# The values' bias taken through the output product once a layer, and every operation in a new order

## The edit

The rows of a softmax sum to one, so a bias on the values adds the same row to every node's context. The new kernel leaves it out of the values and adds bv x Wf to the output bias once a layer: TensorE transposes the broadcast bias (`bvT`), ScalarE and VectorE split it (`bv_hi`, `bv_lo`), TensorE multiplies it by the output weights (`bv_o`), VectorE adds the result to the output bias (`bO`), which `xb` then uses. The values themselves are evicted by ScalarE (`m_val`).

```diff
@@ scalar @@
+            def m_val(n):
+                act.activation(v[:, n % 3, :], bank("v", n)[:, 0:D], ACT.Copy).then_inc(s["m_val"], 1)
+            def bv_hi(pair):
+                act.activation(cT_hi[:], chunks(bank("bvT", pair)), ACT.Copy).then_inc(s["bv_hi"], 1)
@@ vector @@
+            def bv_lo(pair):
+                dve.tensor_tensor(cT_lo[:], chunks(bank("bvT", pair)), cT_hi[:].bitcast(F32), ALU.subtract).then_inc(s["bv_lo"], 1)
-            def m_val(n):
-                dve.tensor_tensor(v[:, n % 3, :], bank("v", n)[:, 0:D], vec_row(4, n // B), ALU.add).then_inc(s["m_val"], 1)
+            def bO(pair):
+                dve.tensor_tensor(vec_row(0, pair), bank("bv_o", pair)[:, 0:D], vec_row(0, pair), ALU.add).then_inc(s["bO"], 1)
@@ tensor @@
+            def bvT(pair):
+                features(vec_row(4, pair), bank("bvT", pair)).then_inc(s["bvT"], 1)
+            def bv_o(pair):
+                nodes_times(bank("bv_o", pair)[:, 0:D], lambda j: cT_hi[:, j, :], lambda j: cT_lo[:, j, :], *region(1, pair), D).then_inc(s["bv_o"], 1)
```

`features` is three transposes, `nodes_times` nine matmuls. Two of the rows of vectors (the values' bias and the gate's bias) share one buffer between the pairs now:

```diff
-VEC_ROW = ((0, 1), (2, 3), (4, 5), (6, 7), (8, 9), (10, 11))
-VECS = 12
+VEC_ROW = ((0, 1), (2, 3), (4, 5), (6, 7), (8, 8), (9, 9))
+VECS = 10
```

Beside this the lists of all engines, the order of the loads and the whole table of banks are new. Of the 48 copies `gpt_copy`, ScalarE does 26 (24 before) and VectorE 22 (24). Of the weight splits, ScalarE rounds 21 pieces (19) and GpSimd 7 (9); VectorE takes the rests of 16 (18) and GpSimd of 12 (10). The first operations of TensorE, as an example (waits left out where they are for semaphores of x or m_h):

```diff
@@ tensor @@
             m_hT(1)
+            pe.wait_ge(s["lo_POOL"], 1)
             pe.wait_ge(s["m_lo"], 2)
             qk(0, 0)
-            pe.wait_ge(s["lo_POOL"], 1)
-            qk(2, 0)
-            pe.wait_ge(s["lo_DVE"], 4)
             qk(3, 0)
-            qk(1, 0)
-            pe.wait_ge(s["lo_DVE"], 5)
-            qk(4, 0)
+            pe.wait_ge(s["lo_DVE"], 3)
             qk(5, 0)
...
+            v_ps(0)
...
+            bvT(0)
...
             s_ps(0)
...
+            bv_o(0)
```

More of the change, by code:

```diff
@@ new lines, in _ @@
+            m_rstd(11)
+            pool.wait_ge(s["m_rstd"], 12)
+            m_shift(11)
+            pool.wait_ge(s["m_shift"], 12)
+            m_h(11)
+            pool.wait_ge(s["z_masked1"], 6)
+            mask_edges(7)
+            pool.wait_ge(w_in["h1"], 32)
+            pool.wait_ge(s["o_ps"], 8)
+            round_weights("h1", 1)
+            pool.wait_ge(w_in["h0"], 32)
+            round_weights("h0", 1)
+            pool.wait_ge(w_in["g1"], 32)
+            round_weights("g1", 1)
@@ new lines, in _ @@
+            gpt_copy(2, 0)
+            act.wait_ge(s["g_gadd"], 3)
+            g_gate(2)
+            act.wait_ge(s["gpt_ps1"], 1)
+            gpt_copy(1, 0)
+            act.wait_ge(s["z_masked0"], 2)
+            z_small(0, 1)
+            g_h(3)
+            act.wait_ge(s["z_masked2"], 2)
+            z_small(2, 1)
+            act.wait_ge(s["gc_ps"], 1)
+            gc_copy(0)
+            act.wait_ge(s["s_max"], 5)
+            s_exp(4)
+            act.wait_ge(s["h_ps"], 3)
+            g_th(2)
@@ new lines, in _ @@
+            act.wait_ge(s["pv_norm"], 1)
+            y_exp(0)
+            act.wait_ge(s["v"], 5)
+            m_val(4)
+            act.wait_ge(s["z_masked1"], 2)
+            z_small(1, 1)
+            z_exp(0, 1)
+            act.wait_ge(s["v"], 6)
+            m_val(5)
+            act.wait_ge(s["pt_ps"], 5)
+            pt_copy(4)
+            act.wait_ge(s["g_hT"], 4)
+            g_hi(3)
+            z_exp(2, 1)
+            act.wait_ge(s["c_ps"], 5)
+            round_cT(4)
+            z_exp(1, 1)
@@ L1146, in _ @@
+            act.wait_ge(s["s_max"], 6)
+            s_exp(5)
             act.wait_ge(s["m_hT"], 7)
@@ L1241, in _ @@
             g_th(4)
+            act.wait_ge(s["gpt_ps2"], 4)
+            gpt_copy(2, 3)
+            act.wait_ge(s["g_gadd"], 5)
+            g_gate(4)
+            act.wait_ge(s["v"], 7)
+            m_val(6)
+            act.wait_ge(s["z_max1"], 4)
+            z_exp(1, 3)
+            act.wait_ge(s["pt_ps"], 7)
+            pt_copy(6)
+            act.wait_ge(s["z_max0"], 4)
+            z_exp(0, 3)
+            act.wait_ge(s["v"], 8)
+            m_val(7)
+            act.wait_ge(s["g_shift"], 6)
@@ new lines, in _ @@
+            z_small(2, 4)
+            act.wait_ge(s["qk"], 26)
+            qe(3, 4)
+            act.wait_ge(s["z_max0"], 5)
+            z_exp(0, 4)
+            act.wait_ge(s["g_shift"], 7)
+            g_h(6)
+            act.wait_ge(s["qk"], 28)
+            qe(1, 4)
+            qe(2, 4)
+            act.wait_ge(s["z_masked1"], 5)
+            z_small(1, 4)
+            act.wait_ge(s["qk"], 29)
+            qe(5, 4)
+            act.wait_ge(s["sdT_ps"], 6)
+            g_sdT(5)
+            act.wait_ge(s["z_max2"], 5)
@@ new lines, in _ @@
+            z_small(1, 5)
+            act.wait_ge(s["pv_rden"], 5)
+            z_exp(0, 5)
+            act.wait_ge(s["o_ps"], 8)
+            bv_hi(1)
+            act.wait_ge(s["z_max2"], 6)
+            z_exp(2, 5)
+            act.wait_ge(s["h_ps"], 7)
+            g_th(6)
+            act.wait_ge(s["z_max1"], 6)
+            z_exp(1, 5)
+            gc_copy(4)
+            act.wait_ge(s["m_hT"], 11)
+            m_hi(10)
+            act.wait_ge(s["gpt_ps2"], 6)
+            gpt_copy(2, 5)
@@ L1410, in _ @@
             pt_copy(10)
+            act.wait_ge(s["g_gadd"], 9)
+            g_gate(8)
+            act.wait_ge(s["gc_ps"], 8)
+            gc_copy(7)
+            act.wait_ge(s["c_ps"], 11)
+            round_cT(10)
+            act.wait_ge(s["s_max"], 12)
+            s_exp(11)
+            act.wait_ge(s["sdT_ps"], 9)
+            g_sdT(8)
+            m_hi(12)
+            g_th(9)
+            act.wait_ge(s["pt_ps"], 12)
+            pt_copy(11)
+            act.wait_ge(s["x2"], 7)
+            act.wait_ge(s["pv_norm"], 8)
@@ new lines, in _ @@
+            act.wait_ge(s["v"], 13)
+            m_val(12)
+            round_cT(11)
+            act.wait_ge(s["qk"], 37)
+            qe(3, 6)
+            act.wait_ge(s["z_masked1"], 9)
+            z_small(1, 8)
+            z_exp(2, 8)
+            act.wait_ge(s["qk"], 39)
+            qe(5, 6)
+            act.wait_ge(s["g_gadd"], 10)
+            g_gate(9)
+            act.wait_ge(s["z_max1"], 9)
+            z_exp(1, 8)
+            act.wait_ge(s["qk"], 41)
+            qe(4, 6)
+            qe(1, 6)
@@ new lines, in _ @@
+            act.wait_ge(s["m_hT"], 16)
+            m_hi(15)
+            y_exp(8)
+            m_val(13)
+            g_gate(10)
+            act.wait_ge(s["gc_ps"], 10)
+            gc_copy(9)
+            act.wait_ge(s["sdT_ps"], 11)
+            g_sdT(10)
+            g_th(11)
+            act.wait_ge(s["qk"], 43)
+            qe(4, 7)
+            act.wait_ge(s["pt_ps"], 13)
+            pt_copy(12)
+            act.wait_ge(s["z_masked0"], 11)
+            z_small(0, 10)
+            act.wait_ge(s["x2"], 9)
@@ new lines, in _ @@
+            y_exp(9)
+            act.wait_ge(s["c_ps"], 13)
+            round_cT(12)
+            act.wait_ge(s["s_max"], 14)
+            s_exp(13)
+            act.wait_ge(s["qk"], 44)
+            qe(1, 7)
+            act.wait_ge(s["z_masked2"], 11)
+            z_small(2, 10)
+            z_exp(0, 10)
+            act.wait_ge(s["qk"], 46)
+            qe(2, 7)
+            act.wait_ge(s["qk"], 47)
+            qe(3, 7)
+            act.wait_ge(s["z_masked1"], 11)
+            z_small(1, 10)
@@ new lines, in _ @@
+            act.wait_ge(s["z_max2"], 11)
+            z_exp(2, 10)
+            qe(0, 7)
+            act.wait_ge(s["sdT_ps"], 12)
+            g_sdT(11)
+            act.wait_ge(s["z_max1"], 11)
+            z_exp(1, 10)
+            act.wait_ge(s["gpt_ps0"], 11)
+            gpt_copy(0, 10)
+            qe(5, 7)
+            act.wait_ge(s["z_masked2"], 12)
+            z_small(2, 11)
+            act.wait_ge(s["g_gadd"], 12)
+            g_gate(11)
+            act.wait_ge(s["v"], 15)
+            m_val(14)
@@ L2157, in _ @@
-            g_rest1(4)
+            dve.wait_ge(s["d"], 3)
+            mixed(2)
+            dve.wait_ge(s["o_ps"], 7)
+            attended(6)
+            dve.wait_ge(s["g_sdT"], 5)
+            g_sdR(4)
+            dve.wait_ge(s["x1"], 7)
+            g_stats(6)
+            dve.wait_ge(s["x2"], 3)
+            m_stats(10)
+            dve.wait_ge(s["m_stats"], 11)
+            m_mv(10)
+            dve.wait_ge(s["gcT_ps"], 4)
+            pv_norm(3)
+            dve.wait_ge(s["m_hi"], 10)
@@ L2315, in _ @@
             pv_norm(5)
-            z_max(0, 6)
-            dve.wait_ge(s["x2"], 5)
-            m_stats(12)
-            dve.wait_ge(s["g_sdT"], 8)
-            g_sdR(7)
+            dve.wait_ge(s["s_ps"], 10)
+            s_max(9)
+            dve.wait_ge(s["g_hi"], 8)
+            g_lo(7)
+            dve.wait_ge(s["g_sdT"], 7)
+            g_sdR(6)
+            rest_cT(8)
+            dve.wait_ge(s["y_exp"], 6)
+            elu_plus(5)
+            dve.wait_ge(s["z_ps1"], 7)
+            z_masked(1, 6)
             dve.wait_ge(s["z_ps2"], 7)
             z_masked(2, 6)
-            dve.wait_ge(s["y_exp"], 6)
-            elu_plus(5)
-            m_val(10)
+            z_masked(0, 6)
```

(240 more changed lines are left out.)

3534 lines of the change are left out of this document (1514 added, 2020 removed), and 50 rows, old and new, of tables (BANKS, s).

## What the kernel has to compute

```python
h = jnp.maximum(_layernorm(x, axis=-1), 0.0)
x = x + attention(h, adj)      # layers 0 and 2
h = jnp.maximum(_layernorm(x, axis=-1), 0.0)
x = x + graph_attention(h, adj)  # layers 1 and 3

# attention
q = _heads(seq_inputs @ Wq + bq)
k = _heads(seq_inputs @ Wk + bk)
v = _heads(seq_inputs @ Wv + bv)
scores = jnp.einsum('bhqd,bhkd->bhqk', q, k) / np.sqrt(HEAD_SIZE)
bias = jnp.where(graph_mask, 0.0, NEG)[:, None]
probs = jax.nn.softmax(scores + bias, axis=-1)
ctx = jnp.einsum('bhqk,bhkd->bhqd', probs, v)
return ctx @ Wf + bf

# graph attention
h = jnp.einsum('bnd,ade->bane', feat_in, W)
th = jnp.tanh(h)
attn = attn_src + jnp.swapaxes(attn_dst, 2, 3)   # th @ w_src, th @ w_dst
attn = jnp.where(attn >= 0, attn, LEAKY_ALPHA * attn)
attn = jnp.where(mask, jnp.float32(-999.0), attn)
attn = jax.nn.softmax(attn, axis=-1)
feat_out = jax.nn.elu(jnp.einsum('banm,bame->bane', attn, h) + b)
gate = jax.nn.sigmoid(feat_in @ H_w.T + H_b)
return gate * feat_out + (1.0 - gate) * feat_in
```

## The kernel as it stood

| | |
|---|---|
| time, median of 3 runs | 325.13 us (324.86 to 325.54) |
| time of the profiled execution | 325.09 us |
| its span, slowest core | 322.9 us (cores 320.3 to 322.9) |
| granted TensorE clock, mean of each core | 0.930 to 0.954 |
| TensorE busy | 283.5 us, 88% |
| VectorE busy | 277.3 us, 86% |
| ScalarE busy | 255.4 us, 79% |
| GpSimd busy | 196.0 us, 61% |
| chain that ended last | TensorE 65%, VectorE 18%, ScalarE 8%, GpSimd 4% |

### One profiled run, no edit

How to read it: one execution, slowest core, us unless ns; L and a number is a source line. 1 busy time by engine, 2 the same in 40 slices (tenths; PEclk the granted TensorE clock), 3 DMA queues, 4 the chain that set the end, 5 groups by cost and what they waited for, 6 DMA issues and landing times.

```text
span 322.9 us, 7362 instructions; the slowest of 8 cores (320.3 to 322.9 us)
## 1 busy us (share of the span) xinstructions
PE 283.5 (88%) x2492; PEld 245.9 (76%) x2492; DVE 277.3 (86%) x1037; ACT 255.4 (79%) x876; POOL 196.0 (61%) x303
## 2 busy tenths in 40 slices
PE   3799999998999697998999799999999987796571
PEld 3699989997988587886798589898889766574440
DVE  3679796899999989989999998898789999979952
ACT  2476868499989975896997995698998999979871
POOL 4567999515765967885853589844344645645332
PEclk9799999999999977999999999999999999959555
DMA  6996665000000011000000000000000000000001
GB/s 150 254 246 159 186 156 174 2 1 2 1 2 1 2 38 39 0 3 1 2 2 1 3 0 2 0 4 0 2 2 0 28 24 2 24 3 25 24 24 49
DMA packets 16740, 13.24 MB, mean 41 GB/s; under 512 B 2240, under 2 KB 16704, under 8 KB 16704
## 3 DMA queue, kind: packets, MB, share of 16 engines
q1 hardware_dynamic: 16704, 12.79, 14.8%
HBM read 11.21 MB, written 1.57 MB: 40 GB/s over the span
## 4 chain that ended last, share of the span: by engine, by line
PE 65%; DVE 18%; ACT 8%; POOL 4%; DMA 1%; issue 1%; SPq 1%; POOLq 0%; DVEq 0%; ACTq 0%
PE psum L2791 29%; PE psum L2812 12%; PE psum L2866 5%; PE psum L2784 4%; PE psum L2831 4%; ACT LG L999 3%; PE psum L2839 3%; PE psum L2872 3%; DVE LG L1787 2%; PE psum L2822 2%; PE psum L2862 2%; DVE LA L1737 2%; DMA cols<-b_cols 1%; DVE PTG L1791 1%; DVE LA L1726 1%
## 5 line engine op out<-in xcount | busy, mean ns | idle before, releaser
L999 ACT ACTIVATE LG<-LG,neg_max 128x128 f32<-128x128 f32 x192 | 74.6, 395 | 3.8 <-DVE neg_max L1787 3.5
L1787 DVE CUSTOM_DVE_ANT_0 LG<-psum,LG 128x128 f32<-128x128 f32 x192 | 43.2, 283 | 0.1
L378 POOL TENSOR_TENSOR prod<-th,vec 128x384 f32<-128x384 f32 x32 | 34.7, 1104 | 14.0 <-ACT th L985 13.9
L968 ACT ACTIVATE LA<-LA,neg_max 128x128 f32<-128x128 f32 x96 | 37.3, 393 | 2.7 <-DVE neg_max L1726 2.7
L2866 PE MATMUL psum<-idf,LG 128*128 128x128 f32 x192 | 32.5, 300 | 6.8 <-ACT LG L999 6.7
L999 ACT ACTIVATION_READ_ACCUMULATOR LG<-LG,neg_max 128x1 f32 x192 | 37.0, 193 | 0.0
L1781 DVE COPY_PREDICATED_SCALAR psum<-no_edge,no_edge_score 128x512 f32 x48 | 34.7, 740 | 2.6 <-PE psum L2862 2.4
L2866 PEld LDWEIGHTS psum<-idf,LG 128*128 128x128 f32 x192 | 23.9, 152 | 12.7 <-ACT LG L999 8.4
L994 ACT ACTIVATE LG<-psum 128x512 f32<-128x512 f32 x48 | 27.9, 590 | 4.1 <-DVE psum L1781 2.6
L2812 PE MATMUL psum<-hT_hi,w_hi 128*128 128x256 f32 x144 | 27.6, 301 | 1.2 <-DVE hT_lo L1722 1.2
L2791 PE MATMUL psum<-w_hi,gT_hi 128*128 128x384 f32 x96 | 24.9, 369 | 4.2 <-DVE gT_lo L1756 4.2
(11 more groups left out here) (114 smaller groups left out, 851.1 us busy)
## 6 DMA issues: line engine op xcount, KB each, us to landing
stage<-w_hg SPq DMA_DIRECT2D x8, 288.0 KB, 5.3
vec<-vecs SPq DMA_DIRECT2D x12, 192.0 KB, 6.5
stage<-w_vf SPq DMA_DIRECT2D x6, 288.0 KB, 4.9
x<-x SPq DMA_DIRECT2D x8, 192.0 KB, 5.6
out<-x SPq DMA_DIRECT2D x8, 192.0 KB, 1.9
stage<-w_qk SPq DMA_DIRECT2D x6, 192.0 KB, 3.9
LG<-w_qk SPq DMA_DIRECT2D x4, 192.0 KB, 5.4
PTG<-w_qk SPq DMA_DIRECT2D x2, 192.0 KB, 5.4
```

The costliest lines, as they stand in the source:

```text
L378: last = pool.tensor_tensor(prod[:, i, :], th[:], vec_row(2 + i, n // B), ALU.mult)
L968: last = act.activation(head, head, ACT.Exp, scale=-1.0, bias=neg_max[:, 0, h:h + 1], accum_out=rsum[:, h:h + 1])
L999: last = act.activation(head, head, ACT.Exp, scale=-1.0, bias=neg_max[:, 1, a:a + 1], accum_out=den[:, a:a + 1])
L1787: last = dve.tensor_tensor_reduce(head, bank(f"z{q}", n)[:, a % 4 * N:(a % 4 + 1) * N], head, -1.0, HUGE, ALU.add, ALU.min, neg_max[:, 1, ...
```

## Measured

Faster: a run takes 2.7% less time than it did.

The kernel after takes 316.38 us (median of 4 runs, 316.07 to 316.55) against 325.34 us of the kernel before in the same session: ratio 0.9725, 95% interval 0.9705 to 0.9746, so 9.0 us less. The forecast was 322.5 us with a range from 317.5 to 327.5 us.

A forecast was written before the change was run, and what follows sets the result against it. The prediction took TensorE and VectorE, in turns, to bound the kernel between 60 and 270 us. Its terms, -5.1, +3.5, +1 and -2 us, gave about -2.6 us: 322.5 us, range 317.5 to 327.5 us.

The forecast's parts named there:

- relief of VectorE: Values' bias addition and two probability copies leave VectorE, 10.2 us; half counted as on the path, -5.1 us.
- the product of the bias: Three transposes and nine matmuls per attention layer add 4.1 us to TensorE, counted nearly in full, about +3.5 us.
- a later start: Before the first projection: more transfers and masks stand ahead of it, +1 us.
- a shorter drain: Behind attention's last output projection: one context product with its transposes and copies fewer, -2 us.
- The two mis-sized terms: VectorE's 10.2 us, half on the path, at -5.1 us, and TensorE's 4.1 us of bias work at about +3.5 us.
- The strongest way to the other side: From 240 us everybody waits for ScalarE, values reach context products late; with TensorE's 4.1 us, 327 us; slower: chance 0.28.

## Afterwards

### Why the prediction was wrong

The direction was right, the size was not: 2.6 us less were forecast (322.5 us, from 317.5 to 327.5) and 9.0 us less were measured, and 316.38 us lies 1.1 us below the range.

**The main cause is the new order, which the sum did not price.** It had four terms: relief of VectorE (-5.1 us), the product of the bias (+3.5), a later start (+1) and a shorter drain, the stretch behind the last output product of attention (-2). The order in which every engine works through its list is most of the diff. It entered only through the last two terms, its edges, at -1 us together, and the middle was put at nothing. With the new order and the values still evicted by VectorE (and no bias product), the kernel took 319.3 us, ratio 0.9807 (0.9732 to 0.9881): some two thirds of the gain, 6.3 of 9.0 us, without the change that the diff is named after. This run kept the new banks, loads and the few copies and weight splits that changed engines, so they are counted with the order. From 30 to 270 us, on core 1, VectorE was idle for 12.2 us in it instead of 21.2, TensorE for 10.6 instead of 12.5. In the full new kernel TensorE is idle for 7.3 us between 30 and 270 us instead of 12.5, VectorE for 14.0 instead of 21.2 and ScalarE for 26.1 instead of 39.5, and its last output product of attention is added at 268.7 us instead of 277.3 (median of the cores).

**That an order can cost this much through the waits between the engines is shown from the other side.** In the new kernel two of TensorE's products were moved directly behind the work whose result they need, which made it stand still twice, for 2.27 and 2.30 us. The kernel took 326.17 us, 9.8 us more. Another product of TensorE came later by the first move, and VectorE stood still for 4.63 us until it was done, so two moves whose stalls are 4.6 us together cost twice that. The old order had two such stalls, of 2.52 and 1.97 us. They are not easily taken out of it: with two pairs of neighbours exchanged in VectorE's list of the old kernel the first shrank to 1.17 us and the second grew to 2.71, and the time changed by 0.17% at a ratio of 0.9983 (0.9952 to 1.0013), so not measurably. How much of the old order's loss hangs on the two stalls stays open, since no run took both out. That the rest of the old lists keeps such a wait alive is an explanation and not shown.

The steps one by one:

- *Half of VectorE's 10.2 us of relief lies on the path, -5.1 us.* Too large, and it depended on the order. In the old one nothing could be measured of it: with the 16 evictions of the values on ScalarE and no bias work at all the ratio was 0.9991 (0.9955 to 1.0026), while VectorE was 7.0 us less busy from 30 to 270 us. The step took VectorE's 28.69 of 30 us in one stretch for a bound. It is full there, but the chain that ended last was 65% TensorE and 18% VectorE. In the new order the chain is 35% VectorE, and the division is worth 2.7 us there (ratio 0.9725 against 0.9807; within one session 316.53 against 319.3 us, both without the bias product). The relief itself was counted too high as well: VectorE went from 277.3 to 272.6 us and not to 267. Part of that is its own new work for the bias, two splits of 558 ns and two additions of 539 ns, 2.2 us, which the sum left out.
- *TensorE's 4.1 us for the bias product cost +3.5 us.* The duration was right (0.33 and 1.78 us in the first layer, 2.1 us), the price was not. Without that product the new kernel took 316.53 us at a ratio of 0.9716 (0.9630 to 0.9802), the same within the interval, and the last addition of attention came 0.6 us earlier. The rule behind the step, that work on a nearly full engine costs its length, fails here. That 4 us of matmuls are absorbed because the other engines have work in hand at those places is likely, but not shown.
- *The start is 1 us later.* Not shown. The first addition of attention ends at 39.8 us instead of 38.7 in these two traces, but at 39.0 to 39.1 in the three variants of the new order and at 38.4 to 39.4 in the three of the old.
- *The drain is 2 us shorter.* Not shown. From the last addition of attention to the last step it is 41.3 us instead of 42.4, but 42.3 to 42.7 in the three variants of the new order and 40.8 to 42.6 in those of the old.
- *The two mis-sized terms nearly cancel.* Together they were put at -1.6 us and measured about -2.7. That this part of the sum came near is luck; the miss is the order, put at -1 us and measured at -6.3.
- *The strongest way to the other side was ScalarE as the engine that everybody waits for.* It did not come. ScalarE went from 255.4 to 260.8 us of work, and the values' evictions had it wait for 0.3 us in all.

The clock was the rival that the prediction left out. The kernel before had a slow stretch of TensorE in the middle on all cores, after one or both of its stalls of 2.52 and 1.97 us; the one after has none from 30 to 270 us. With transposes that nobody reads put into the two stalls the old order kept the upper level there, and took 0.17% less (at most 0.43%, 1.4 us), although its last addition of attention came 2.1 us earlier. So the low clock in the middle accounts for at most 1.4 of the 9.0 us. The Trainium skill says in "TensorE: Matmul & The Clock Gate", Part 1 on the clock gate, that the throttled state is the default and activity releases it, with an effective 1.2 or 2.4 GHz. The trace agrees: behind the stalls the granted clock is 0.50 and around them 1.00, and it stayed at 1.00 in the middle once the idle time was filled.

The Trainium skill advises in "Perfetto Trace Analysis", under Optimization Strategies, that when TensorE idles for other engines, one should optimize those which block it. The runs here bound that advice: taking 7.0 us of busy time from the blocking VectorE changed nothing (0.9991), nor did moving the operation that TensorE waited for forward in VectorE's list (0.9983), as the next wait grew.

Left open: which of the many exchanges carry the 6.3 us. The two orders differ nearly everywhere, their PSUM banks and loads too, and no part of one was run within the other beyond the two places above. The low clock behind 270 us was not tried, but it can carry little of the gain: from the last addition of attention to the end both kernels need nearly the same time (42.4 and 41.3 us).

### What to carry to other kernels

In a kernel whose engines each follow a fixed list and are 85 to 95% busy, price a new order by itself, and with a wide range: here it was worth some 6.3 us, against 2.7 us for the 8.8 us of work taken from the second fullest engine. What work taken from an engine is worth depends on the order: the same move was worth nothing measurable in the old one. Do not let a product stand directly behind the transpose or the eviction that it needs: moving two products there made stalls of 4.6 us together and cost 9.8 us.

### What the runs showed of the hardware

The granted clock of TensorE fell to half behind two single stalls of 2.52 and 1.97 us, in a middle that is otherwise full of matmuls, each time on seven of the eight cores. It did not fall on any core where the first stall was only 1.17 us, and behind the stall of 2.71 us of the same run it fell on seven. With the stalls filled by transposes that nobody reads (idle time left 0.79 us at the first, 0.71 at the second), it fell on none. The low stretch behind the first stall cost 1.6 us: from the first stalled product to the second it was 10.1 us with it and 8.6 us on the core without. Such filling is cheap, 16 transposes of 128x128 in 1.91 us, but in the old order it bought 0.17%.
